# First feed-forward of a fused decoder: order of rounding casts against ternary chunks, and place of the scan's step-size products

## The chip, the cores and the metric

One Trainium2 chip, all 8 cores, one launch. Each core works on its own half of one of the four batch rows of a two-layer decoder. The time is device microseconds of the slowest core; a profiled execution of the same program gives the trace.

## The reference, cut to what matters

Six blocks are added to x one after another: self attention, cross attention, a sparse feed-forward (the first one), latent attention, a selective scan over the context, and a feed-forward with ternary weights. The change touches the kernel's stage for the first feed-forward. What is computed there is this, with work for later blocks laid beside it:

```
h = silu(x @ w_gate) * (x @ w_up)                 # 512 -> 2048
h_sparse = keep of each group of 4 the 2 largest in magnitude
x = x + h_sparse @ w_down                         # 2048 -> 512

dt = softplus(dt_low @ dt_proj_w + dt_proj_b)     # the scan's step size, used later
wq = clip(round(w / mean|w|), -1, 1)              # ternary weights of the last feed-forward, three matrices
```

## The kernel before, in words

The stage is `stage_ffn0`. It writes five instruction queues by hand: SyncE (all DMAs), GpSimd (POOL), ScalarE (ACT), VectorE (DVE) and TensorE (PE). Each queue runs in its written order, and semaphores tie them together; so the order inside a queue decides what waits behind what.

**Pieces and units.** The 2048 hidden columns are cut into 16 pieces of 128, n = 0 to 15 (`NPIECE`). Four pieces make one of four units, c = n // 4 (`M` = 4, `C0` = 4). For each piece TensorE makes the gate and the up product over 512 tokens, 24 matmuls in all (`gate_up`, lines 111 to 113; a product of float32 is split in a rounded part "hi" and its remainder "lo", `mm3`, three matmuls for one). Pieces 0 and 1 are half done in the stage before. ScalarE makes silu(n) (line 1104), VectorE multiplies it with the up product, h(n) (line 1234). The PSUM banks are double, so piece n needs h(n - 2). When a unit's four pieces are there, its selection runs: magnitudes (`h_abs`, ScalarE, line 1061), comparisons (`compare`, line 1167), two rank steps (`rank_a`, line 1176, `rank_b`, line 1183), the selection itself (`select`, line 1190), the rounding of h (`h_hi`, ScalarE, line 1068) and its remainder (`h_lo`, VectorE, line 117). Then TensorE makes the unit's down product, `down_of(c)`, 48 matmuls. The last unit's selection runs in two halves of 256 tokens (unit numbers 3 and 4 in the code); its down product takes the first half first.

**Order on TensorE:** pieces 0 to 2 (with the scan's low projection behind 1), the total of the ternary sums and the four step-size products `project_dt` (line 1326), pieces 3 to 9, down(0), pieces 10 and 11, down(1), pieces 12 to 15, down(2), down(3).

**Weights.** For each piece SyncE loads 512 KB of gate and up weights (`load_gu`, line 973, shown as down_raw in the trace) and 256 KB of down weights (line 994, shown as base), each into two buffers. ScalarE rounds them (`gate_up_hi`, line 132, two pieces ahead; `d_hi`, line 1054), GpSimd makes the remainders (line 117). The rounded gate and up weights live in a ring of 3, the down weights in two unit slots; so d_hi of a piece in unit 2 waits for down(0), and of one in unit 3 for down(1).

**Ternary chunks.** The three ternary matrices go through the stage in 24 chunks (`NCHUNK`) over 4 buffers (`NT_BUF`): SyncE loads chunk q, ScalarE scales it (line 1117), VectorE rounds and clips it in two steps (`ternary`, lines 1214 and 1216), SyncE stores it (line 984) and only then loads chunk q + 4 (line 979). `BESIDE` says how many chunks go beside each piece; ScalarE and VectorE do them right behind silu(n) and h(n). SyncE stores those of piece n - 1 behind the loads for piece n, and the loads for the next piece are behind those stores.

**Order on ScalarE for a piece:** `h_abs` of the unit before (if n begins a unit), gate_up_hi(n + 2), in units 2 and 3 at the third piece `h_hi` of the unit before, the four `softplus` at piece 3, silu(n), the chunks, d_hi(n). **Order on VectorE** around h(n): the lists `ahead`, `behind` and `beside` place the selection steps of the unit before; in units 2 and 3 compare and rank_a stand ahead of the first h, rank_b and select ahead of the second, h_lo behind the third. **GpSimd:** gate/up remainder of piece n + 2, down remainder of n, and in units 2 and 3 the scan's inputs.

Behind the last down product VectorE adds it to x, and the stage goes on with the transposes and projections for the latent attention (lines 1354, 1366).

## Time and profile before

| what | us |
| --- | --- |
| three runs: median, lowest, highest | 678.16, 677.16, 688.69 |
| the profiled execution's own time | 676.17 |
| its span, slowest core (7 and 3) | 674.1 |
| spans of the other cores | 669.1 to 673.4 |
| mean granted TensorE clock, cores 0 to 7 | 0.945 (core 7) to 0.958 |
| TensorE busy, core 7 | 590.0 (88%) |
| VectorE, ScalarE, GpSimd busy, core 7 | 493.7, 395.2, 381.3 |
| the stage on core 7 | from about 134 to 310 |

The profile is of one execution, and its times are counted from the first instruction of the core. A bracket at the end of a timeline row gives the idle time of the engine before that instruction and what released it. A granted clock of 1.00 is 2.4 GHz, of 0.50 is 1.2 GHz. All rows below are of core 7.

### The profile page before, as it was taken

The numbers are of one execution on the slowest core, as the hardware profiler recorded it, in microseconds if no ns is written. First come the engines' busy times: TensorE is split into PE (matmuls) and PEld (weight loads), VectorE is DVE, ScalarE is ACT, GpSimd is POOL, SyncE is SP. The second block draws the span as 40 slices with busy tenths as digits, with TensorE's granted clock in tenths as the row PEclk, the third lists the DMA queues.
The fourth block names the chain that finished last, engine by engine and source line by source line (L and its number), as shares of the span: only waits on it lengthen the run. The fifth ranks groups of instructions, "written<-read, shape, count | busy, mean of one in ns | idle before, by whom it ended". The sixth has DMA issues, their size and how long they took to land.

```text
span 674.1 us, 8180 instructions; the slowest of 8 cores (669.1 to 674.1 us)
## 1 busy us (share of the span) xinstructions
PE 590.0 (88%) x2634; PEld 440.1 (65%) x2634; DVE 493.7 (73%) x771; ACT 395.2 (59%) x708; POOL 381.3 (57%) x352
## 2 busy tenths in 40 slices
PE   1878899899999899895779979999999999999765
PEld 0666664677787677674567757677676868776422
DVE  2587569616989899846787877878787888885474
ACT  4476647478356545233768655767676676766324
POOL 2135563154826554025579997787979697665200
PEclk9998999997999798896798979999999999999969
DMA  8715362165717974303513434342514442217000
GB/s 248 237 59 147 111 177 74 33 199 171 202 53 216 260 184 143 116 0 69 150 32 71 106 71 106 54 107 49 99 45 75 101 55 70 56 33 257 1 0 32
DMA packets 32681, 71.91 MB, mean 107 GB/s; under 512 B 5584, under 2 KB 10960, under 8 KB 32000
## 3 DMA queue, kind: packets, MB, share of 16 engines
q1 hardware_dynamic: 32640, 71.40, 40.3%
q8 instruction: 21, 0.34, 0.2%
q14 instruction: 20, 0.16, 0.1%
HBM read 60.97 MB, written 4.92 MB: 98 GB/s over the span
## 4 chain that ended last, share of the span: by engine, by line
PE 33%; DVE 11%; issue 4%; ACT 3%; POOL 2%; DVEq 0%; ACTq 0%
PE pair_o L2235 7%; PE pair_o L2218 5%; PE pair_t L2269 3%; DVE scan_state L2082 3%; PE pair_g L111 2%; PE pair_g L113 2%; PE pair_g L112 2%; PE pair_s L111 2%; PE pair_s L113 2%; PE pair_s L112 2%; PE pair_s L2205 2%; PE pair_s L2206 2%; DVE X L2077 1%; DVE pair_nmax L2064 1%; DVE pair_qr_swapped L2042 1%
## 5 line engine op out<-in xcount | busy, mean ns | idle before, releaser
L2082 DVE TENSOR_TENSOR_SCAN scan_state<-scan_da,scan_state 128x512 f32<-128x512 f32 x64 | 101.3, 1583 | 5.9 <-POOL scan_state L1860 5.2
L1860 POOL TENSOR_TENSOR scan_state<-scan_u,scan_rows_b 128x512 f32<-128x512 f32 x64 | 99.1, 1550 | 0.8 <-DMA scan_rows_c<-bc_dram 0.8
L1874 POOL TENSOR_TENSOR scan_state<-scan_state,scan_rows_c 128x256 f32<-128x256 f32 x64 | 53.5, 836 | 49.3 <-DVE scan_state L2082 49.3
L2064 DVE TENSOR_REDUCE pair_nmax<-pair_s 128x1 f32<-128x512 f32 x64 | 43.8, 684 | 36.8 <-PE pair_s L2206 36.8
L2235 PE MATMUL pair_o<-pair_pt,pair_v 128*128 128x256 f32 x256 | 62.6, 389 | 6.4 <-DVE X L2077 6.4
L1876 POOL TENSOR_TENSOR scan_y<-scan_y,scan_state 128x256 f32<-128x256 f32 x64 | 58.1, 908 | 5.0
L2235 PEld LDWEIGHTS pair_o<-pair_pt,pair_v 128*128 128x128 f32 x256 | 48.9, 194 | 16.4 <-issue 9.1
L111 PE MATMUL bank<-ffn_xt,ffn_wgu 128*128 128x512 f32 (+1 forms) x144 | 55.0, 382 | 5.2 <-DVE ffn_h L1234 3.5
L1992 ACT COPY pair_pt<-pair_t 128x512 f32<-128x512 f32 x64 | 37.5, 585 | 35.1 <-PE pair_t L2269 35.0
L112 PE MATMUL bank<-ffn_xt,ffn_wgu 128*128 128x512 f32 (+1 forms) x144 | 54.4, 377 | 0.0
L113 PE MATMUL bank<-ffn_xt,ffn_wgu 128*128 128x512 f32 (+1 forms) x144 | 54.3, 377 | 0.0
L2218 PE MATMUL pair_o<-pair_wo,pair_ot 128*128 128x512 f32 x112 | 52.6, 592 | 0.0
L117 POOL TENSOR_TENSOR ffn_wd<-base,ffn_wd 128x512 fp32r<-128x512 f32 x16 | 23.1, 1442 | 45.8 <-ACT ffn_wd L1054 45.6
L117 POOL TENSOR_TENSOR ffn_wgu<-down_raw,ffn_wgu 128x1024 fp32r<-128x1024 f32 x14 | 37.3, 2666 | 18.2 <-ACT ffn_wgu L132 18.2
L1945 ACT ACTIVATE pair_probs<-pair_s,pair_nmax 128x512 f32<-128x512 f32 x64 | 44.0, 687 | 5.3 <-DVE pair_nmax L2064 5.1
L1941 ACT ACTIVATE scan_da<-scan_dt,scan_a_all 128x512 f32<-128x512 f32 x64 | 46.4, 726 | 0.0
L2269 PEld LDWEIGHTS pair_t<-ident,pair_probs 128*128 128x128 f32 x256 | 32.1, 142 | 18.6 <-issue 15.5
L117 POOL TENSOR_TENSOR pair_w<-base,pair_w 128x384 fp32r<-128x384 f32 (+1 forms) x31 | 37.3, 1208 | 10.7 <-ACT pair_w L1419 10.6
L2269 PE MATMUL pair_t<-ident,pair_probs 128*128 128x128 f32 x256 | 38.9, 275 | 0.0
L111 PE MATMUL pair_s<-pair_kn,pair_qn 128*128 128x512 f32 x64 | 30.8, 481 | 8.2 <-DVE pair_qn L2059 4.8
L111 PEld LDWEIGHTS bank<-ffn_xt,ffn_wgu 128*128 128x128 f32 x144 | 28.2, 196 | 13.0 <-issue 8.3
L111 PE MATMUL pair_g<-latent_cq,pair_w 128*128 128x512 f32 x72 | 30.4, 422 | 4.1 <-issue 2.2
(299 smaller groups left out, 1632.2 us busy)
## 6 DMA issues: line engine op xcount, KB each, us to landing
ternary_raw<-in_ffn_w SPq DMA_DIRECT2D x24, 352.0 KB, 5.0
down_raw<-in_ffn_w SPq DMA_DIRECT2D x16, 512.0 KB, 5.5
ternary_abs<-in_ffn_w SPq DMA_DIRECT2D x20, 352.0 KB, 5.0
base<-in_pair_w SPq DMA_DIRECT2D x8, 576.0 KB, 5.2
wq_dram<-ternary_quant SPq DMA_DIRECT2D x24, 176.0 KB, 2.7
base<-in_ffn_w SPq DMA_DIRECT2D x16, 256.0 KB, 4.7
scan_rows_b<-bc_dram SPq DMA_DIRECT2D x16, 256.0 KB, 5.2
pair_wo<-in_pair_w SPq DMA_DIRECT2D x8, 512.0 KB, 6.0
```

The lines of the kernel that those rows point to most:

```text
L111: pe.matmul(out, a[0], b[0], start=start, stop=False)
L112: pe.matmul(out, a[0], b[1], start=False, stop=False)
L113: return pe.matmul(out, a[1], b[0], start=False, stop=stop)
L117: return engine.tensor_tensor(out, full, hi.bitcast(F32), ALU.subtract)
L1860: pool.tensor_tensor(st[:, m % 3], g.u[:, ct], rows_b[:, n % NROW], ALU.mult).then_inc(s["dbu"], 1)
L1874: pool.tensor_tensor(own, own, rows_c[:, n % NROW], ALU.mult).then_inc(s["z"], 1)
L1876: pool.tensor_tensor(g.y[:, ct], g.y[:, ct], own, ALU.add).then_inc(s["y"], 1)
L2064: dve.tensor_reduce(nmax[:, q:q + 1], sc[q % 2][:], AX_X, ALU.max, negate=True).then_inc(s["nmax"], 1)
L2082: dve.tensor_tensor_scan(st[:, n % 3], da[:, n % 2], st[:, n % 3], 0.0, ALU.mult, ALU.add).then_inc(s["scan"], 1)
L2218: last = pe.matmul(out[:], ot[:, slot(r, u), cols], g.wo1[:, r % 2, u * D:(u + 1) * D], start=u == 0, stop=u == U - 1)
L2235: done = pe.matmul(out[:, cols], v[:, k, u * DV:(u + 1) * DV], pt[:, k, cols], start=k == 0, stop=k == NP - 1)
L2269: turned = pe.transpose(tb[q % 2][:, k * P:(k + 1) * P], pr_[:, q, k * P:(k + 1) * P], g.ident[:])
```

## The change

It has three parts. (1) `project_dt`: the products for column tiles 0, 1 and 2 are issued between the gate and the up half of pieces 3, 4 and 5, the fourth behind piece 5; the four softplus go from piece 3 to piece 6. (2) Order on ScalarE: d_hi(n) goes ahead of the piece's chunks; d_hi(8) goes to piece 9 (`down_pieces`, on GpSimd too), with the rounding of unit 1 (`h_hi(1)`) behind it; the magnitudes of unit 2 (`h_abs(2)`) go to piece 11, behind silu(11), and `h_hi(2)` goes ahead of silu(12). (3) Order on VectorE: `h_lo(1)` goes behind h(9); `compare(2)` goes behind h(11), ahead of the chunks of piece 11; rank_a, rank_b, select and h_lo of unit 2 all go ahead of h(12). The last two chunks are laid out as one each at pieces 14 and 15 instead of both at 14 (`BESIDE`), and ScalarE scales both at piece 14.

```diff
--- before.py
+++ after.py
@@ -957,11 +957,15 @@
             return g.wgu[:, v - C0 + 2, y].rearrange("p (j t) -> p j t", j=M)
 
 
-        BESIDE = (0, 0, 2, 2) + (0, 0, 0, 0) + (3, 3, 3, 3) + (3, 3, 2, 0)
+        BESIDE = (0, 0, 2, 2) + (0, 0, 0, 0) + (3, 3, 3, 3) + (3, 3, 1, 1)
 
         def chunks(n):
 
             return range(sum(BESIDE[:n]), sum(BESIDE[:n + 1])) if n >= 0 else ()
+
+        def down_pieces(n):
+
+            return () if n == 2 * M else (n - 1, n) if n == 2 * M + 1 else (n,)
 
         d_load = (s["wd_load0"], s["wd_load1"])
 
@@ -1031,8 +1035,10 @@
                     if n + 2 < NPIECE:
                         gate_up_lo(pool, g, n + 2)
                     c, j = n // M, n % M
-                    pool.wait_ge(s["wd_hi"], n + 1)
-                    lo_part(pool, wd[:, c % 2, j, 1], draw[:, n % 2], wd[:, c % 2, j, 0]).then_inc(s["wd_lo"], 1)
+                    for k in down_pieces(n):
+                        pool.wait_ge(s["wd_hi"], k + 1)
+                        slot = wd[:, k // M % 2, k % M]
+                        lo_part(pool, slot[:, 1], draw[:, k % 2], slot[:, 0]).then_inc(s["wd_lo"], 1)
                     if n > 2 * M:
                         if c == 2:
                             scan_inputs(j - 1)
@@ -1084,8 +1090,14 @@
                     act.wait_ge(s["dt_ps"], ct + 1)
                     act.activation(g.dt[:, ct], dt_bank[ct][:], ACT.Softplus, bias=dt_bias(g, ct)).then_inc(s["dt"], 1)
 
+                def scaled_at(n):
+
+                    if n < NPIECE - 2:
+                        return chunks(n)
+                    return [q for k in (n, n + 1) for q in chunks(k)] if n == NPIECE - 2 else ()
+
                 for c in range(C0):
-                    if c:
+                    if 0 < c < C0 - 1:
                         h_abs(c - 1)
                     for j in range(M):
                         n = M * c + j
@@ -1093,9 +1105,9 @@
                             if n + 2 >= RING:
                                 act.wait_ge(s["gu_ps"], n + 3 - RING)
                             gate_up_hi(act, g, n + 2)
-                        if c >= 2 and j == 2:
-                            h_hi(c - 1)
-                        if n == 3:
+                        if n == M * (C0 - 1):
+                            h_hi(C0 - 2)
+                        if n == M + 2:
                             for ct in range(CT):
                                 softplus(ct)
                         act.wait_ge(s["gu_ps"], n + 1)
@@ -1109,14 +1121,19 @@
                             low_in()
                             for ct in range(CT):
                                 skipped(ct)
-                        for q in chunks(n):
+                        if n == M * (C0 - 1) - 1:
+                            h_abs(C0 - 2)
+                        for k in down_pieces(n):
+                            d_hi(k)
+                        if n == 2 * M + 1:
+                            h_hi(1)
+                        for q in scaled_at(n):
 
                             act.wait_ge(t_load[q % NT_BUF], 16 * (q // NT_BUF + 1))
                             act.wait_ge(s["t_mrec"], 1)
                             weight = chunk(q)[0]
                             act.activation(traw[:, q % NT_BUF], traw[:, q % NT_BUF], ACT.Identity, bias=magic[:],
                                            scale=mrec[:, weight:weight + 1]).then_inc(s["t_scaled"], 1)
-                        d_hi(n)
                         if c == 1 and j == M - 1:
                             h_hi(0)
                 for v in (C0 - 1, C0):
@@ -1218,25 +1235,23 @@
                 dve.memset(magic[:], MAGIC)
                 dve.memset(ones[:], 1.0).then_inc(s["ones"], 1)
 
-                ahead = ((compare,), (rank_a,), (), ())
-                behind = ((), (), (rank_b,), (select, h_lo))
-                beside = ((compare, rank_a), (rank_b, select), (), ())
+                ahead = ((), (), (), ()), ((compare,), (rank_a,), (), ()), ((compare, rank_a), (rank_b, select), (), ()), (
+                    (rank_a, rank_b, select, h_lo), (), (), ())
+                behind = ((), (), (), ()), ((), (), (rank_b,), (select, h_lo)), ((), (h_lo,), (), ()), ((), (), (), ())
                 for c in range(C0):
                     for j in range(M):
-                        if c:
-                            for step in (ahead if c == 1 else beside)[j]:
-                                step(c - 1)
-                        elif j == 2:
+                        for step in ahead[c][j]:
+                            step(c - 1)
+                        if c == 0 and j == 2:
                             means()
                         dve.wait_ge(s["sg"], M * c + j + 1)
                         if c >= 2:
                             dve.wait_ge(s["h_lo"], c - 1)
                         dve.tensor_tensor(h[:, c % 2, j], sg[:, j % 2], up[j % 2][:], ALU.mult).then_inc(s["h"], 1)
-                        if c == 1:
-                            for step in behind[j]:
-                                step(0)
-                        if c >= 2 and j == 2:
-                            h_lo(c - 1)
+                        for step in behind[c][j]:
+                            step(c - 1)
+                        if c == 2 and j == M - 1:
+                            compare(2)
                         for q in chunks(M * c + j):
                             ternary(q)
                 for step in (compare, rank_a, rank_b, select):
@@ -1334,6 +1349,8 @@
                             pe.wait_ge(s["h"], n - 1)
                         for which, bank in enumerate((gp, up)):
                             done = gate_up(pe, g, n, which, bank[j % 2], slice(HALF if n < 2 else 0, NT))
+                            if which == 0 and M <= n + 1 <= M + 2:
+                                project_dt(n + 1 - M)
                         done.then_inc(s["gu_ps"], 1)
                         if n == 2 * M + 1:
                             pe.wait_ge(s["dt"], CT)
@@ -1342,8 +1359,8 @@
                             project_low()
                         if n == 2:
                             total()
-                            for ct in range(CT):
-                                project_dt(ct)
+                        if n == M + 1:
+                            project_dt(CT - 1)
                     if c > 1:
                         down_of(c - 1)
                 down_of(C0 - 1)
```

## Rows read from the trace of the kernel before

**Rows 1.** TensorE's timeline: start us, us, engine, line, operation, count [idle before, releaser]

```profile
149.65 4.28 PE L1326 MATMUL bank<-rest 16*128 16x512 f32 x8
...
174.49 0.47 PE L111 MATMUL bank<-ffn_xt,ffn_wgu 128*128 128x512 f32 x1 [1.39 <-DVE ffn_h L1234]
...
196.38 0.39 PE L111 MATMUL bank<-ffn_wd,ffn_hh 128*128 128x512 f32 x1
...
207.29 0.39 PE L111 MATMUL bank<-ffn_xt,ffn_wgu 128*128 128x512 f32 x1
...
221.60 0.79 PE L111 MATMUL bank<-ffn_wd,ffn_hh 128*128 128x512 f32 x1 [3.24 <-DVE ffn_hh L117]
...
254.04 0.47 PE L111 MATMUL bank<-ffn_xt,ffn_wgu 128*128 128x512 f32 x1 [2.07 <-DVE ffn_h L1234]
...
261.43 0.50 PE L111 MATMUL bank<-ffn_wd,ffn_hh 128*128 128x512 f32 x1
...
275.02 0.50 PE L111 MATMUL bank<-ffn_wd,ffn_wgu 128*128 128x512 f32 x1 [2.41 <-DVE ffn_wgu L117]
...
287.87 1.03 PE L1354 MATMUL bank<-ident,ffn_abs 128*128 128x128 f32 x8
```

**Rows 2.** two stretches: length, busy time (count) of each engine, PEclk, DMA share, GB/s

```profile
150.00:165.00 15.00, 15.00 (x45) 10.09 (x44) 8.69 (x11) 11.51 (x17) 6.77 (x4) 0.77 0.55 171
216.00:284.00 68.00, 60.23 (x235) 47.77 (x234) 61.45 (x90) 31.38 (x38) 29.22 (x19) 0.90 0.66 185
```

**Rows 3.** ScalarE's timeline, columns as in rows 1

```profile
154.05 1.28 ACT L1085 ACT_TABLE_LOAD   x1
155.34 2.42 ACT L1085 ACTIVATE scan_dt<-bank,ctx_small 128x512 f32<-128x512 f32 x4
...
207.55 0.62 ACT L1054 CAST ffn_wd<-base 128x512 fp32r<-128x512 f32 x1 [9.25 <-PE bank L113]
...
225.58 1.04 ACT L132 CAST ffn_wgu<-down_raw 128x1024 fp32r<-128x1024 f32 x1 [4.49 <-DMA down_raw<-in_ffn_w]
...
265.70 2.01 ACT L1061 ACTIVATE ffn_abs<-ffn_h 128x1024 f32<-128x1024 f32 x2 [3.18 <-DVE ffn_h L1234]
```

**Rows 4.** instructions on tile ffn_h: duration ns min/median/max, first and last start us, forms

```profile
L1061 ACT ACTIVATE ffn_abs<-ffn_h x5: 1044/1912/1913, 165.0 to 266.7; 128x2048 f32<-128x2048 f32 x3, 128x1024 f32<-128x1024 f32 x2
...
L1068 ACT CAST ffn_hh<-ffn_h x3: 1896/1905/1912, 190.6 to 253.4; 128x2048 fp32r<-128x2048 f32 x3
...
L117 DVE TENSOR_TENSOR ffn_hh<-ffn_h,ffn_hh x3: 2285/2292/3865, 192.5 to 259.1; 128x2048 fp32r<-128x2048 f32 x3
```

**Rows 5.** VectorE's timeline, columns as in rows 1

```profile
206.29 2.50 DVE L1190 SCALAR_TENSOR_TENSOR ffn_h<-ffn_rank,ffn_h 128x512 f32<-128x512 bf16 x4
...
234.82 6.81 DVE L1167 TENSOR_TENSOR ffn_ge<-ffn_abs 128x1536 bf16<-128x1536 f32 x3 [0.28 <-ACT ffn_abs L1061]
241.66 1.43 DVE L1176 TENSOR_TENSOR ffn_rank<-ffn_ge 128x512 bf16<-128x512 bf16 x4
...
249.34 0.75 DVE L1183 TENSOR_TENSOR ffn_rank<-ffn_rank,ffn_ge 128x512 bf16<-128x512 bf16 x2
...
253.21 0.68 DVE L1234 TENSOR_TENSOR ffn_h<-ffn_sg,bank 128x512 f32<-128x512 f32 x1
```

**Rows 6.** the sync engine's queue, issues in order of time

```profile
218.03 0.44 SPq L973 DMA_DIRECT2D down_raw<-in_ffn_w  x1
...
258.98 0.45 SPq L994 DMA_DIRECT2D base<-in_ffn_w  x1
```

**Rows 7.** DMA issues from 190 to 270 us: KB each, median us to landing

```profile
down_raw<-in_ffn_w SPq DMA_DIRECT2D x4, 512.0 KB, 7.0
...
base<-in_ffn_w SPq DMA_DIRECT2D x6, 256.0 KB, 6.0
```

**Rows 8.** VectorE's two ternary steps by source line, columns as in rows 4

```profile
L1214 DVE TENSOR_SCALAR ternary_quant<-ternary_raw x24: 514/621/2730, 151.7 to 264.2; 128x704 bf16<-128x704 f32 x24
...
L1216 DVE TENSOR_SCALAR ternary_quant<-ternary_quant x24: 343/346/2405, 153.1 to 264.7; 128x704 bf16<-128x704 bf16 x24
```

## The prediction

> **What bounds the kernel now.** I read the execution's own time and the cores' spans first: they lie close together, and I work on core 7, one of the two longest. The change touches only the first feed-forward, so the next view is TensorE's timeline there [rows 1]. The reader is to see that TensorE sets the end of this stage: from 149.65, the step-size products ahead of piece 3, to 287.87 (the first transpose behind the stage) it works almost without a break. Four stalls stand in its brackets: 1.39 before piece 6, 3.24 before the down product of unit 1, 2.07 before piece 15 and 2.41 before that of unit 3, together 9.1 us. The rest of the loss is clock. In a window of 15 us the mean granted clock was 0.77, in one of 68 us it was 0.90 [rows 2]: 15 x 0.23 + 68 x 0.10 = 10.2 us. The engine ran at 1.2 instead of 2.4 GHz behind the small step-size products and behind stalls. So 19 us is the most that this stage can return.
>
> Undisturbed a piece takes (196.38 - 174.49) / 4 = 5.47 us and a down product 207.29 - 196.38 = 10.91 us [rows 1]. Next I read ScalarE, VectorE and the DMA queue for what sets those stalls [rows 3 to 8]. Pieces are numbered n = 0 to 15, a unit is four pieces.
>
> **Step-size products apart (pieces 3 to 5).** No instruction is added: the four products keep their some 4.2 us of TensorE between pieces 2 and 3, now about 1 us each inside pieces 3, 4 and 5 and behind 5. ScalarE does the four softplus at piece 6 instead of ahead of silu(3): 2.42 us for the four and a table load of 1.28 us on either side of them [rows 3], 5.0 us. What goes is the low clock: 0.23 x 15 = 3.45 us of loss. I take 2.8, as part of the gap to full clock was in the products themselves. The 1.39 stall before piece 6 goes as well: piece 3 now ends at 149.65 + 5.47 + 1.05 = 156.2, some 5 us earlier (three products and its part at 1.2 GHz are gone), so the absolute values of unit 0, the long compare and h(4) follow in time. Counted at full clock, piece 9 ends at 149.65 + 7 x 5.47 + 4.2 = 192.2, against 196.38: 4.2 us gained. The cost: the softplus block sits ahead of silu(6). It makes silu(6), h(6), the second rank step, h(7), the selection and both roundings of unit 0 up to 3 us later against TensorE; h_lo(0) ended at 192.5 + 2.29 = 194.8 before [rows 4], a cover of 1.6 us. I charge 1.3 us of new stall at down(0) (bounds 0 and 3), so it starts at 193.5: **2.9 us gained so far**.
>
> **Roundings of unit 1 earlier.** In before, ScalarE stood 9.25 us at the down-weight cast of piece 8, which needs down(0) to be finished, with silu(9) behind it [rows 3]. After the change this cast comes behind silu(9), beside that of piece 9, and the rounding of h of unit 1 follows at once. TensorE: down(0) to 204.4, pieces 10 and 11 to 215.3. VectorE goes from h_lo(0), which ends at about 193.5 instead of 194.8, so the selection of unit 1 ends near 207.6 (206.29 + 2.50 = 208.8 before [rows 5], less 1.2). ScalarE's rounding takes 1.91 and VectorE's remainder 2.29 to 3.87 [rows 4], so it is ready at 212 to 213.5, ahead of 215.3. The 3.24 stall goes, and with it the low clock behind it (down(1) lasted from 221.60 to about 254.04 - 2.07 - 3 x 5.47 = 235.6, 14.0 us against 10.91 [rows 1]). Pieces 12 and 13 then end at 215.3 + 10.9 + 10.9 = 237.2. **TensorE would be some 9 us ahead here.** POOL gets the two down-weight remainders of pieces 8 and 9 in a row behind the gate/up remainder of piece 11; only scan inputs are queued behind them, which the scan needs much later. I cost that at nothing; if it were late, SP's transfer of the piece 10 down weights would be, with a cover of some 8 us before unit 2's product.
>
> **What is late next: unit 2.** This is the decisive step, and the reason why I don't add those 9 us to the answer. The new order on VectorE ahead of h(12) is: compare(2), three ternary chunks, rank, second rank, selection, then the remainder h_lo(2), which waits for ScalarE's h_hi(2); silu(12) too is behind h_hi(2). Before, only compare(2) and the first rank step were ahead of h(12). TensorE needs h(12) for piece 14.
>
> When does it begin? With h(11), and that is bound by the DMA: silu(11) stands behind the gate/up cast of piece 13, which waited 4.49 us for its 512 KB and ran from 225.58 to 226.62 [rows 3]. Its transfer was issued at 218.03 [rows 6], behind three stores that each wait for a ternary chunk of piece 9; landing took 7.0 us in the median there [rows 7]. Those ternary chunks now stand behind h_lo(1). From VectorE: h_lo(1) ends at 212 to 213.5, three chunks take 3 x (0.51 + 0.34) = 2.6 at the shortest; a single one took up to 2.73 + 2.41 [rows 8], and I let three take at most 6.6. So the third is done at 214.6 to 220, and I take 216.2. The issue is then at 217, silu(11) starts at 225.5, about 1 us earlier. So TensorE's lead of 6 us at this place reaches the weights of piece 13 with only 1 us of it.
>
> From h(11), done at 226.8: absolute values 1.91 [rows 4], compare 6.81 [rows 5], three chunks 3.0 (2.6 to 5), first rank 1.4, second rank and selection 253.21 - 249.34 = 3.9 [rows 5], h_hi 1.91, h_lo 2.29 [rows 4], h(12) 0.7, and 0.1 of handovers: 21.9 us, so h(12) ends at 248.7. Piece 13 ended at 237.2: **a new stall of 11.5 us before piece 14**, and piece 14 starts later than before (254.04 - 2.07 - 5.47 = 246.5). Bounds: 8 us if the transfer lands 3.5 us sooner, 15 if chunks take 5 us and the landing is late.
>
> The Trainium skill, page "SBUF — State Buffer", section "Who interferes with whom", says that VectorE operations with two inputs in SBUF, or in a two-port mode, and GpSimd exclude each other for whole instructions. The trace agrees in kind: the ternary step took 0.51 us at the least and 2.73 at the most [rows 8]. By that rule, with GpSimd idle then, the chunks here would take 2.6 and the sum would be 0.4 us less.
>
> **To the end of the stage.** Piece 14 starts behind a long idle time, so I add 1.8 us for a low clock, as piece 15 lost behind its 2.07 stall (261.43 - 254.04 = 7.39 against 5.47; bounds 0 and the 3.1 of down(1)): it ends at 255.9 to 256, piece 15 at 261.4, the same as before, where down(2) started at 261.43 [rows 1]. h(13) is no stall any more: it needs silu(13) and three chunks behind h(12), done near 253. Then the tail: before, ScalarE's absolute values of the first half of unit 3 started at 265.70, waiting for h(15) [rows 3], which stood behind h_lo(2) and two chunks. Now h_lo(2) is long done and one chunk less stands there. silu(15) and h(15) end at 262.8. The down-weight cast of piece 15 is still ahead of the absolute values and waits for its 256 KB, issued at 258.98 before [rows 6] and near 259.5 now; it lands 3 to 6 us later (6.0 was the median of such transfers [rows 7], and before it was in time for a cast ahead of 265.70). I take 264.0 for the absolute values (263.5 to 266). From there to down(3) it was 275.02 - 265.70 = 9.3 us: 273.3, against 272.2 at which down(2) ends. The stall shrinks from 2.41 to 1.1. down(3) took 287.87 - 275.02 = 12.85 with a low clock in it; I take 11.9, between this and 10.91. The stage ends at 285.2 instead of 287.87: **2.7 us less**. The later stages start from it with their own order unchanged; their transfers are issued from the weights' end on, and the first of them is needed only behind the stage's end.
>
> The profiled execution took 676.17 us with a span of 674.1, so 2.1 lie around it; it is 2.0 under the median of 678.16. By the trace the sum is 676.17 - 2.7 = 673.5; against the median 678.16 - 2.7 = 675.5, which I forecast. A measurement tells about 2% from no change, 13.6 us here.
>
> **Rivals.**
> A. *The order works out as drawn.* If the 512 KB for piece 13 land 5 us sooner than before (the three chunks in their shortest time, and a landing of 4 us instead of 7.0), h(11) ends near 221.5 and h(12) near 242.5; the stall at piece 14 is 5 us, piece 15 ends at 255, the tail has slack and ends near 277.5: 10 us less, 668. For it: 7.0 us is the median over a crowded stretch. Against: VectorE hands out the chunks, it starts unit 1 only 1.2 us earlier, and the crowd stays. If the new stall fell to 2 us besides, some 16 of the 19 us would come, 662.
> B. *The new stall decides to the other side.* The remainder of unit 2 ahead of h(12) puts the chunks of pieces 12 to 15 behind it too; each has a round trip (store, load of the chunk four on, cast). With h(12) at 252 (chunks at 5 us, landing 2 us late) piece 15 ends at 265.5 with low clock, the last three chunks end past 263, and the draw transfer of piece 15 lands at 268. Then the tail starts 3 us later than before and the stage ends 5 us later: 683. It decides from h(12) later than 250.5. For it: a late landing has cost ScalarE 4.49 us before [rows 3]. Against: one chunk less in front of h(15).
> C. *The change doesn't do what it says: spread products don't hold the clock.* Then the low clock stays behind piece 3, 2.8 us less are gained in front, but as the DMA and VectorE set h(11), only 1 to 2 reach the end: 677.
> D. *More low clock.* A stall of 3.24 was followed by a low clock that cost down(1) 3.1 us [rows 1]; if the 11.5 us of idle time brings as much again as the 1.8 us counted, it is 1.8 more: 677.3. For it: the idle time is over three times as long. Against: each of the other stalls was followed by one such stretch only. The Trainium skill, page "TensorE: Matmul & The Clock Gate", section "Why this matters for your kernels", warns that idle gaps between bursts put the engine back to its low clock; it speaks against this change, as the stall in the middle of unit 3 is new.
>
> **How the numbers follow.** My case (669 to 679) 0.56, A 0.12, B 0.16, C 0.08, D 0.08. The range takes the sums of A and B in: 667 to 683. Over 2% faster needs all of A and more, 0.05; over 2% slower needs B and another loss, 0.03; within 2% 0.92. The likeliest case gives 675.5.
>
> **What would show it.** Right: no low clock at pieces 3 and 4; no stall before piece 6 and down(1); silu(11) at 223 to 227; a stall of 8 to 15 us before piece 14, released by h(12) on VectorE behind the remainder of unit 2; no stall before piece 15; the stage's end 0 to 6 us earlier. Wrong: piece 14 waiting under 5 us, or silu(11) directly behind piece 11's end, or the first three pieces still at 1.2 GHz.

## The result, and the profile after

The changed kernel took 683.1 us (median of 6 runs, 682.0 to 686.2), the kernel before 679.2 on the same chip: a ratio of 1.0066, with a 95% interval of 1.0038 to 1.0094. I had forecast 2.7 us less than before; it takes 3.9 us more (2.6 to 6.4 by the interval). The time lies 7.6 us over my 675.5 and just past the end of my range. In runs 9, 10 and 11 some cores ran at a lower clock for part of the execution, so of these I read only the cores named and give no ratio.

The cores do not start the stage at the same moment, so I count from here on from the start of piece 2, the first product on piece 2's weights behind the scan's low projection. It starts at 143.84 on core 7 before and at 146.99 after. A stage's length is the time from there to the first transpose behind the stage [rows 1]. It was 144.0 us on core 7 before, and 144.7 on core 7 after. Over the eight cores the mean went from 141.9 (139.6 to 144.6) to 144.9 (143.8 to 147.3). So the stage itself is 3.0 us longer, and the core that I had worked on was one of the slower ones in it. Stage lengths and events, here and below, are read from one profiled execution of each kernel.

TensorE's timeline after, core 7 (start us, us, engine, line, operation, count [idle before, releaser]), for the rows that answer to [rows 1]; the first is piece 2:

```profile
146.99 0.50 PE L111 MATMUL bank<-ffn_xt,ffn_wgu 128*128 128x512 f32 x1
...
174.14 0.50 PE L111 MATMUL bank<-ffn_xt,ffn_wgu 128*128 128x512 f32 x1
...
196.04 0.39 PE L111 MATMUL bank<-ffn_wd,ffn_hh 128*128 128x512 f32 x1
...
213.69 0.47 PE L111 MATMUL bank<-ffn_xt,ffn_wgu 128*128 128x512 f32 x1 [1.11 <-DVE ffn_h L1250]
...
219.24 0.39 PE L111 MATMUL bank<-ffn_wd,ffn_hh 128*128 128x512 f32 x1
...
254.03 0.76 PE L111 MATMUL bank<-ffn_xt,ffn_wgu 128*128 128x512 f32 x1 [12.81 <-DVE ffn_h L1250]
...
267.43 0.39 PE L111 MATMUL bank<-ffn_wd,ffn_hh 128*128 128x512 f32 x1
...
280.38 0.50 PE L111 MATMUL bank<-ffn_wd,ffn_wgu 128*128 128x512 f32 x1 [1.88 <-DVE ffn_wgu L117]
...
291.67 0.60 PE L1371 MATMUL bank<-ident,ffn_abs 128*128 128x128 f32 x4
```

The reader is to see four things. The stall before piece 6 is gone (174.14 has no bracket). The 3.24 before down(1) is gone too: down(1) starts at 72.2 us behind piece 2 (219.24), against 77.8 before. In their place one stall of 12.81 stands before piece 14. And a small one of 1.11, before piece 11, waits for h(9); I had none there.

Two stretches after (length, busy time and count of each engine, PEclk, DMA share, GB/s), the first for the window of [rows 2], the second behind the long stall:

```profile
150.00:165.00 15.00, 15.00 (x62) 10.75 (x61) 7.68 (x14) 10.74 (x14) 8.81 (x6) 1.00 0.61 193
...
250.00:262.00 12.00, 7.97 (x25) 6.39 (x26) 10.90 (x10) 8.37 (x11) 8.55 (x5) 0.62 0.37 101
```

With the small step-size products spread over pieces 3 to 5 the granted clock is 1.00 where it was 0.77. Behind the stall it falls to 0.62.

What ScalarE did behind the moved waits, from down(0) to the selection of unit 2:

```profile
207.21 1.14 ACT L1060 CAST ffn_wd<-base 128x512 fp32r<-128x512 f32 x2 [7.81 <-PE bank L113]
...
212.98 1.91 ACT L1074 CAST ffn_hh<-ffn_h 128x2048 fp32r<-128x2048 f32 x1 [4.63 <-DVE ffn_h L1207]
214.79 2.71 ACT L1135 ACTIVATE ternary_raw<-ternary_raw,ternary_magic,ternary_mrec 128x704 f32<-128x704 f32 x3
217.41 1.03 ACT L132 CAST ffn_wgu<-down_raw 128x1024 fp32r<-128x1024 f32 x1
218.34 0.58 ACT L1116 ACTIVATE ffn_sg<-bank 128x512 f32<-128x512 f32 x1
...
228.98 1.05 ACT L132 CAST ffn_wgu<-down_raw 128x1024 fp32r<-128x1024 f32 x1 [4.47 <-DMA down_raw<-in_ffn_w]
229.93 0.59 ACT L1116 ACTIVATE ffn_sg<-bank 128x512 f32<-128x512 f32 x1
...
249.06 1.90 ACT L1074 CAST ffn_hh<-ffn_h 128x2048 fp32r<-128x2048 f32 x1 [11.68 <-DVE ffn_h L1207]
```

Row by row: the two down-weight casts wait 7.81 us for down(0); the rounding of unit 1 waits 4.63 us for the selection; and behind these two waits stand the three chunks of piece 9, the cast for piece 12 and silu(10) (218.34). The chunks' stores and the load for piece 13 follow from them on the sync engine's queue, and the load's issue is 5.7 us later than at 218.03 [rows 6], 2.5 us if both are counted from piece 2:

```profile
223.71 0.45 SPq L977 DMA_DIRECT2D down_raw<-in_ffn_w  x1
```

VectorE's timeline after: the selection of unit 1, its remainder h_lo(1), the first and the third chunk of piece 9, h(10), and then from the compare of unit 2 to h(12):

```profile
208.19 4.76 DVE L1207 SCALAR_TENSOR_TENSOR ffn_h<-ffn_rank,ffn_h 128x512 f32<-128x512 bf16 x4
...
214.92 2.29 DVE L117 TENSOR_TENSOR ffn_hh<-ffn_h,ffn_hh 128x2048 fp32r<-128x2048 f32 x1 [1.38 <-ACT ffn_hh L1074]
217.13 0.52 DVE L1231 TENSOR_SCALAR ternary_quant<-ternary_raw 128x704 bf16<-128x704 f32 x1
...
218.76 2.73 DVE L1231 TENSOR_SCALAR ternary_quant<-ternary_raw 128x704 bf16<-128x704 f32 x1
221.53 1.31 DVE L1233 TENSOR_SCALAR ternary_quant<-ternary_quant 128x704 bf16<-128x704 bf16 x1
222.76 0.68 DVE L1250 TENSOR_TENSOR ffn_h<-ffn_sg,bank 128x512 f32<-128x512 f32 x1
...
233.23 4.60 DVE L1184 TENSOR_TENSOR ffn_ge<-ffn_abs 128x1536 bf16<-128x1536 f32 x3 [1.99 <-ACT ffn_abs L1067]
...
238.83 1.64 DVE L1231 TENSOR_SCALAR ternary_quant<-ternary_raw 128x704 bf16<-128x704 f32 x1
240.51 2.37 DVE L1233 TENSOR_SCALAR ternary_quant<-ternary_quant 128x704 bf16<-128x704 bf16 x1
...
243.61 1.42 DVE L1193 TENSOR_TENSOR ffn_rank<-ffn_ge 128x512 bf16<-128x512 bf16 x4
...
246.53 2.50 DVE L1207 SCALAR_TENSOR_TENSOR ffn_h<-ffn_rank,ffn_h 128x512 f32<-128x512 bf16 x4
250.99 2.29 DVE L117 TENSOR_TENSOR ffn_hh<-ffn_h,ffn_hh 128x2048 fp32r<-128x2048 f32 x1 [1.96 <-ACT ffn_hh L1074]
253.20 0.68 DVE L1250 TENSOR_TENSOR ffn_h<-ffn_sg,bank 128x512 f32<-128x512 f32 x1
```

Between h_lo(1) and h(10) VectorE has no idle time. ScalarE had scaled the first chunk some 1.4 us before VectorE took it up, and silu(10) was done at 218.92, 3.8 us before h(10). So on this stretch VectorE's own queue, with the chunks behind h_lo(1), is what ends last, and not the two waits on ScalarE.

From h(11) on the chain is as drawn in the prediction: h(12) is the last of it, directly behind unit 2's remainder, and it releases piece 14. The same selection takes 2.50 us for unit 2, with GpSimd idle, and 4.76 for unit 1 (3.64 on core 2, 4.76 or 4.77 on the other seven). There GpSimd's timeline shows the two down-weight remainders in a row, for which I had charged nothing; the last two rows are what ran beside the chunks of piece 11:

```profile
207.91 3.08 POOL L117 TENSOR_TENSOR ffn_wd<-base,ffn_wd 128x512 fp32r<-128x512 f32 x2 [6.15 <-ACT ffn_wd L1060]
...
236.12 2.59 POOL L1030 TENSOR_SCALAR scan_u<-scan_u,started 128x256 f32<-128x256 f32 x1
...
240.05 2.63 POOL L117 TENSOR_TENSOR ffn_wgu<-down_raw,ffn_wgu 128x1024 fp32r<-128x1024 f32 x1
```

The Trainium skill, page "SBUF — State Buffer", section "Who interferes with whom", says that a VectorE instruction with two inputs in SBUF contends with a GpSimd instruction that reads SBUF, and calls the port pair that they share an exclusive lock. The trace agrees: 2.26 us more for the selection beside 3.08 us of GpSimd.

### The profile page after: what moved, and what is told of

It is laid out like the page before. It is cut to its first block, busy times and chain, and to the rows that moved or that the text cites. A ratio compares the mean times of both kernels' runs of the same rounds, so it can differ in the third digit from the quotient of the medians.

```text
span 681.3 us, 8178 instructions; the slowest of 8 cores (672.2 to 681.3 us)
## 1 busy us (share of the span) xinstructions
PE 585.5 (86%) x2632; PEld 436.1 (64%) x2634; DVE 490.2 (72%) x771; ACT 395.6 (58%) x708; POOL 382.5 (56%) x352
## 4 chain that ended last, share of the span: by engine, by line
PE 32%; DVE 10%; issue 4%; ACT 3%; POOL 2%; DVEq 0%; ACTq 0%
PE pair_o L2252 7%; PE pair_o L2235 5%; PE pair_t L2286 3%; DVE scan_state L2099 3%; PE pair_g L111 2%; PE pair_g L113 2%; PE pair_g L112 2%; PE pair_s L111 2%; PE pair_s L113 2%; PE pair_s L112 2%; PE pair_s L2222 2%; PE pair_s L2223 2%; DVE pair_nmax L2081 1%; DVE X L2094 1%; DVE pair_qr_swapped L2059 1%
## 5 line engine op out<-in xcount | busy, mean ns | idle before, releaser
L117 POOL TENSOR_TENSOR ffn_wgu<-down_raw,ffn_wgu 128x1024 fp32r<-128x1024 f32 x14 | 35.8, 2556 | 36.6 <-ACT ffn_wgu L132 36.6
```

What stands on the lines that cost most here:

```text
L117: return engine.tensor_tensor(out, full, hi.bitcast(F32), ALU.subtract)
```

## The experiments

All are timed against the kernel before on the same chip. "Stage" is the mean length over the cores, as above. The events are means over the cores, in us behind the start of piece 2: the end of h(10), the start of silu(11), the end of h(12).

| kernel | ratio (95%) | stage | h(10) ends | silu(11) starts | h(12) ends |
| --- | --- | --- | --- | --- | --- |
| before | 1 | 141.9 | 73.9 | 81.7 | 99.1 |
| after | 1.0066 (1.0038 to 1.0094) | 144.9 | 76.7 | 83.6 | 107.5 |
| 1 dt_only | 0.9969 (0.9953 to 0.9985) | 137.3 | 71.9 | 78.7 | 95.5 |
| 2 unit2_old | 1.0022 (0.9999 to 1.0045) | 141.4 | 77.0 | 83.6 | 100.4 |
| 3 gu13_first | 1.0069 (1.0053 to 1.0084) | 145.2 | 77.8 | 80.3 | 106.5 |
| 4 both | 0.9993 (0.9973 to 1.0013) | 138.9 | 77.0 | 78.9 | 98.8 |
| 5 unit2_only | 1.0036 (1.0001 to 1.0071) | 142.0 | 71.5 | 78.6 | 103.9 |
| 6 unit1_only | 1.0035 (1.0005 to 1.0065) | 142.1 | 76.7 | 84.1 | 101.5 |
| 7 dt_gu13 | 0.9980 (0.9957 to 1.0003) | 137.6 | 72.5 | 76.7 | 95.7 |
| 8 scan_last | 1.0172 (1.0151 to 1.0193) | 151.0 | 76.7 | 83.6 | 106.4 |
| 9 chunks9_first | cores 2 to 5 only | 138.0 | 72.0 | 78.7 | 97.3 |
| 10 dt_block | cores 2 and 3 only | 152.2 | 80.9 | 89.1 | 113.0 |
| 11 chunks9_cmp | cores 0, 1, 4, 5 only | 136.5 | 72.0 | 78.6 | 96.7 |
| 12 chunks9_cmp_again | 0.9965 (0.9947 to 0.9983) | 138.0 | 72.6 | 79.6 | 97.2 |

**1. The first part alone (dt_only).** The kernel before with the spread step-size products and the softplus at piece 6:

```diff
                             done = gate_up(pe, g, n, which, bank[j % 2], slice(HALF if n < 2 else 0, NT))
+                            if which == 0 and M <= n + 1 <= M + 2:
+                                project_dt(n + 1 - M)
...
-                        if n == 3:
+                        if n == M + 2:
                             for ct in range(CT):
                                 softplus(ct)
```

> The kernel before with the first part alone: step-size products between the halves of pieces 3 to 5, softplus at piece 6. Theory (the loss sits in unit 2 alone, the first part only gains): down(0) starts 49.0 us behind piece 2 as in the changed kernel, instead of 52.3 in the mean of the cores; the 3.3 us reach the end in part, because the DMA sets h(11): 677, 1 to 3 us under before. Rival (the softplus block at piece 6 and the split products cost something): 680 or more.

It is a little faster than before, 675.95 against 678.42, and the interval lies below 1; the stage is 4.6 us shorter. The low clock is gone, here on core 4:

```profile
150.00:165.00 15.00, 15.00 (x62) 10.75 (x61) 11.17 (x14) 11.12 (x15) 9.33 (x6) 1.00 0.57 169
```

So this part does what I forecast of it, and what it gives reaches the end. The loss is in the other two. On cores 0, 3 and 4 VectorE's selection of unit 1 took 5.8 us here too, beside a down-weight and a gate/up remainder on GpSimd, against 2.50 on the other five; the stage was 138.2 us on those three and 136.8 on the five.

**2. Unit 2's selection and rounding back (unit2_old).** The changed kernel, with the compare of unit 2 left behind h(11):

```diff
-                        if n == M * (C0 - 1):
+                        if n == M * (C0 - 1) + 2:
                             h_hi(C0 - 2)
...
-                    (rank_a, rank_b, select, h_lo), (), (), ())
-                behind = ((), (), (), ()), ((), (), (rank_b,), (select, h_lo)), ((), (h_lo,), (), ()), ((), (), (), ())
+                    (rank_a,), (rank_b, select), (), ())
+                behind = ((), (), (), ()), ((), (), (rank_b,), (select, h_lo)), ((), (h_lo,), (), ()), ((), (), (h_lo,), ())
```

> The changed kernel with unit 2's selection steps and remainder back behind h(12), h(13) and h(14) on VectorE, and its rounding back ahead of silu(14) on ScalarE; compare(2) stays behind h(11). Theory: the 12 to 13 us wait ahead of piece 14 shrinks to under 3 us, a wait of 1 to 4 us ahead of piece 15 comes back, down(2) starts near 112 us behind piece 2 instead of 120.4, and the time is 672 to 676. Rival (h(12) is late because h(11) and the chunks are late by the DMA, whatever is between): the wait ahead of piece 14 stays over 8 us and the time over 680.

h(12) is 7.1 us earlier than after, the stage 3.5 us shorter. But the wait before piece 14 is still 4.2 to 6.2 us where I expected under 3; on core 3:

```profile
247.10 0.77 PE L111 MATMUL bank<-ffn_xt,ffn_wgu 128*128 128x512 f32 x1 [5.92 <-DVE ffn_h L1250]
```

And the time, 679.62, is above the 672 to 676 that I expected. Unit 2's order is a cost, but not the only one: silu(11) is as late as in after (83.6), 4.9 us behind dt_only. Something ahead of it costs as well.

**3. The load for piece 13 sooner (gu13_first).** It goes ahead of the stores of piece 9's chunks:

```diff
-                    if 4 <= n + 2 < NPIECE:
+                    if 4 <= n + 2 < NPIECE and n != 11:
...
+                    if n == 10:
+                        load_gu(13)
```

> The changed kernel with the 512 KB load for piece 13 issued ahead of the three stores of piece 9's chunks. Theory (the chain of VectorE and ScalarE work from h(11) to h(12), 22.6 us, is most of the wait, the DMA the smaller part): silu(11) starts 5 to 8 us sooner, the wait ahead of piece 14 falls from 12.8 to 5 to 8 us, time 676 to 679. Rival (the DMA is only busy elsewhere, and what is taken out of the queue here comes back at the chunks): the wait stays over 11 us, time 682 or more.

silu(11) came 3.3 us sooner and the wait before piece 14 fell to 8.5 to 11.5 us, less than I expected of either, and the kernel took 682.58; so the stage did not get shorter (145.2). The reason: h(11) ended only 1.1 us sooner (83.8 against 84.9), and h(12) 1.0. On core 2, for one, silu(11) ended at 78.8, but VectorE was in the chunks of piece 10 until 82.1; they took 5.7 us there and 3.6 in after.

**4. Both edits (both).**

> Both edits together, the old order of unit 2 and the early load for piece 13. Theory: compare(2) starts 5 us sooner as well, so no wait over 2 us is left ahead of pieces 14 and 15; 668 to 672, faster than before by 1% or more. Rival (chunk round trips then set piece 15 and the tail): no better than the old order of unit 2 alone, 674 to 676.

Together they give 138.9, and 678.01 against 678.42, where I had expected 668 to 672: with unit 2's order back the sooner load is worth 2.5 us of stage, in after nothing. Why it is worth that here and nothing there was not taken apart.

**5. Only unit 2's order beside the first part (unit2_only), 6. only unit 1's (unit1_only).** In the one, `down_pieces(n)` is `(n,)` and unit 1's rounding and the chunks up to piece 10 stand as before; in the other, `beside`, `h_abs`, `h_hi` and `BESIDE` for unit 2 stand as before, and this of the change is kept:

```diff
+                        if n == 2 * M + 1:
+                            for k in down_pieces(n):
+                                d_hi(k)
+                            h_hi(1)
                         for q in chunks(n):
...
-                        d_hi(n)
+                        if n not in (2 * M, 2 * M + 1):
+                            d_hi(n)
...
-                        if c >= 2 and j == 2:
+                        if (c, j) in ((2, 1), (3, 2)):
                             h_lo(c - 1)
```

> The changed kernel with unit 1 and the cast order up to piece 10 as before; what is left is the first part (products apart) and the new order of unit 2 with its chunks. Theory (unit 2's order is the larger loss by itself): against the first part alone (675.95) it loses 5 to 8 us, 681 to 684, with a wait of 8 to 12 us ahead of piece 14. Rival (the loss needs the early d_hi and rounding of unit 1, which delay h(10) and h(11)): under 679.

> The first part and the new order of unit 1 alone (down-weight cast of piece 8 at piece 9, rounding and remainder of unit 1 a piece earlier, ahead of piece 9's chunks). Theory (what the earlier rounding wins at down(1), 2 to 3 us, is lost again since h(10) and h(11) come 3 to 5 us later behind it, as in the changed kernel): 675 to 679, no better than the first part alone at 675.95; down(1) starts at 72 to 73 us behind piece 2, h(11) ends at 84 to 85. Rival (the early rounding is a gain and only unit 2 loses): 672 to 674.

Each alone costs the stage some 4.7 us over dt_only (142.0 and 142.1), and both together 7.6 (144.9). unit2_only took 682.31 us, as expected, but its wait before piece 14 was 3.5 to 7.0 us and not 8 to 12; unit1_only took 682.35, above my 675 to 679. The stage took 139.2 to 148.5 us over the cores of unit1_only and 139.4 to 144.0 over those of unit2_only. The place of unit 1's loss in unit1_only, first on ScalarE, core 5 (its piece 2 starts at 144.4):

```profile
204.65 1.15 ACT L1060 CAST ffn_wd<-base 128x512 fp32r<-128x512 f32 x2 [7.82 <-PE bank L113]
...
210.41 1.91 ACT L1074 CAST ffn_hh<-ffn_h 128x2048 fp32r<-128x2048 f32 x1 [4.61 <-DVE ffn_h L1201]
212.22 2.71 ACT L1127 ACTIVATE ternary_raw<-ternary_raw,ternary_magic,ternary_mrec 128x704 f32<-128x704 f32 x3
...
215.77 0.59 ACT L1110 ACTIVATE ffn_sg<-bank 128x512 f32<-128x512 f32 x1
```

These are the two waits of after, with nothing of unit 2 changed. VectorE on the same core, h_lo(1), the first chunk of piece 9 and h(10):

```profile
212.35 2.29 DVE L117 TENSOR_TENSOR ffn_hh<-ffn_h,ffn_hh 128x2048 fp32r<-128x2048 f32 x1 [1.37 <-ACT ffn_hh L1074]
214.56 0.52 DVE L1225 TENSOR_SCALAR ternary_quant<-ternary_raw 128x704 bf16<-128x704 f32 x1
...
219.22 0.68 DVE L1245 TENSOR_TENSOR ffn_h<-ffn_sg,bank 128x512 f32<-128x512 f32 x1
```

Again VectorE is busy from h_lo(1) to h(10), while silu(10) was done at 216.36. The rounding itself came sooner, as drawn: h_lo(1) ends at 71.5 against 75.0 in dt_only. But h(10) is 4.8 us later and silu(11) 5.4.

**7. The first part with the sooner load (dt_gu13).** dt_only with the edit of 3.

> The first part alone, with the 512 KB load for piece 13 issued ahead of the stores of piece 9's chunks. Theory (h(11) is set by this load, and unit 2's chain by h(11)): silu(11) 3 to 5 us sooner, the wait ahead of piece 15 under 1.5 us, 672 to 674. Rival (the DMA gives the time back at the chunks, whose landings then end the chain): 675 to 677.

silu(11) came 2.0 us sooner, h(11) only 0.8, and the stage did not change (137.6 against 137.3; 0.9980 against 0.9969). In this surrounding the rival's number was right: the load for piece 13 is no bound by itself.

**8. GpSimd's scan inputs out of the way (scan_last).** The changed kernel, with the four scan inputs behind GpSimd's last remainder:

```diff
-                    if n > 2 * M:
-                        if c == 2:
-                            scan_inputs(j - 1)
-                        elif j == 1:
-                            scan_inputs(C0 - 1)
+                for ct in range(CT):
+                    scan_inputs(ct)
```

> The changed kernel with GpSimd's four scan-input pairs (about 11 us) behind its last weight remainder, so that GpSimd is idle beside VectorE's selection of unit 1 and the chunks of piece 11. Theory (GpSimd and VectorE hold each other up): the selection of unit 1 falls from 4.8 to about 2.5 us, the three chunks of piece 11 from 5.9 to about 3.5, the wait ahead of piece 14 from 12.8 to 9 to 11 us, time 679 to 681. Rival (their length is due to something else, such as the DMA): nothing moves, 682 to 684.

689.71 us, slower by 6 us of stage, and the waits that I had wanted to shorten hardly moved: 4.7 us for the chunks of piece 11 instead of 5.9, and 11.1 to 13.0 us before piece 14 instead of 12.0 to 13.7. First, on six of the eight cores the selection of unit 1 kept its length on VectorE, and what stood beside it on GpSimd were the down-weight remainders (core 7):

```profile
208.38 4.56 DVE L1204 SCALAR_TENSOR_TENSOR ffn_h<-ffn_rank,ffn_h 128x512 f32<-128x512 bf16 x4
```

```profile
208.12 3.07 POOL L117 TENSOR_TENSOR ffn_wd<-base,ffn_wd 128x512 fp32r<-128x512 f32 x2 [6.17 <-ACT ffn_wd L1057]
```

On cores 4 and 5 it began only 66.0 and 64.5 us behind piece 2, when these remainders were done, and took 2.49 and 2.50. So those two in a row, not the scan, lengthen it. Second, the scan's work moved beside the tail, where VectorE's selection of the last unit's first half is on the path. VectorE and then GpSimd in scan_last, core 7:

```profile
276.51 1.60 DVE L1197 TENSOR_TENSOR ffn_rank<-ffn_rank,ffn_ge 128x256 bf16<-128x256 bf16 x2
278.75 2.50 DVE L1204 SCALAR_TENSOR_TENSOR ffn_h<-ffn_rank,ffn_h 128x256 f32<-128x256 bf16 x4
...
284.24 1.21 DVE L117 TENSOR_TENSOR ffn_wgu<-ffn_h,ffn_wgu 128x1024 fp32r<-128x1024 f32 x1
```

```profile
276.67 1.29 POOL L1032 TENSOR_TENSOR scan_u<-scan_u,scan_dt 128x512 f32<-128x512 f32 x1
...
279.10 1.52 POOL L1032 TENSOR_TENSOR scan_u<-scan_u,scan_dt 128x512 f32<-128x512 f32 x1
```

and the same selection in after, core 2, where GpSimd has no such work:

```profile
279.22 1.43 DVE L1207 SCALAR_TENSOR_TENSOR ffn_h<-ffn_rank,ffn_h 128x256 f32<-128x256 bf16 x4
```

From the compare to the end of the remainder it took 13.2 us instead of 8.2, and the stall before down(3) was 6.2 to 7.7 us instead of 1.2 to 2.2.

**9. The chunks ahead of the waits (chunks9_first).** unit1_only, with the three chunks of piece 9 ahead of the two casts and the rounding on ScalarE, and ahead of the remainder on VectorE:

```diff
-                        if n == 2 * M + 1:
-                            for k in down_pieces(n):
-                                d_hi(k)
-                            h_hi(1)
                         for q in chunks(n):
...
-                        if n not in (2 * M, 2 * M + 1):
-                            d_hi(n)
+                        for k in down_pieces(n):
+                            d_hi(k)
+                        if n == 2 * M + 1:
+                            h_hi(1)
...
-                        if (c, j) in ((2, 1), (3, 2)):
+                        if c == 3 and j == 2:
                             h_lo(c - 1)
                         for q in chunks(M * c + j):
                             ternary(q)
+                        if c == 2 and j == 1:
+                            h_lo(c - 1)
```

> The first part and the new order of unit 1, but with piece 9's three chunks ahead of the down-weight casts and of the rounding and remainder of unit 1, on ScalarE and VectorE. Theory (unit 1's early rounding loses because the chunks, the cast of piece 12 and silu(10) stand behind its waits): chunks of piece 9 are done 3 to 5 us sooner than in the kernel with unit 1 alone, h(10) and h(11) come back to 72 to 74 and 79 to 82 us behind piece 2 (76.7 and 85.4 there), the time is 673 to 677 against 682.35. Rival (h(10) is late because the selection itself ends late by GpSimd's two remainders in a row): h(10) stays at 75 or later, time over 679.

On cores 2 to 5 h(10) is at 72.0 instead of 76.7, silu(11) at 78.7 instead of 84.1, and the stage takes 138.0 instead of 142.1. This is the decisive run: the remainder h_lo(1) is as early as in unit1_only (it ends at 71.4, there 71.5), only what had stood behind it stands in front, on both engines. ScalarE in it, core 4 (piece 2 at 144.2):

```profile
207.05 0.98 ACT L1123 ACTIVATE ternary_raw<-ternary_raw,ternary_magic,ternary_mrec 128x704 f32<-128x704 f32 x1 [9.67 <-DMA ternary_raw<-in_ffn_w]
...
209.22 1.12 ACT L1060 CAST ffn_wd<-base 128x512 fp32r<-128x512 f32 x2
210.25 1.91 ACT L1074 CAST ffn_hh<-ffn_h 128x2048 fp32r<-128x2048 f32 x1
...
214.34 0.59 ACT L1110 ACTIVATE ffn_sg<-bank 128x512 f32<-128x512 f32 x1
```

The casts and the rounding have no bracket any more: they lie behind the wait for a chunk's data, by the end of which down(0) is done; the selection is done at 207.80, before the rounding's turn. As the casts come later, the remainders miss the selection, which is back at 2.50 us (VectorE):

```profile
205.30 2.50 DVE L1199 SCALAR_TENSOR_TENSOR ffn_h<-ffn_rank,ffn_h 128x512 f32<-128x512 bf16 x4
```

So this run undoes two things at once, the chunks' place behind the rounding and the longer selection, and how the 4.1 us divide between them was not taken apart. The longer selection can account for up to 2.3 us of h(10) (4.76 less 2.50): nothing on the way from it over the rounding, h_lo(1) and the chunks to h(10) waits for anything else on core 5 of unit1_only.

**10. The change without its first part (dt_block).**

> The changed kernel without its first part: the four step-size products in one block ahead of piece 3, the softplus there too. Theory (the first part gains some 2 to 5 us in whatever surroundings, by the low clock behind the block and by an earlier silu(3)): 685 to 688, the low clock back at piece 3. Rival (with h(11) bound by chunks and DMA the first part is hidden): 682 to 684, as the changed kernel.

The low clock is back, on core 3:

```profile
150.00:165.00 15.00, 15.00 (x46) 10.11 (x45) 5.45 (x9) 10.98 (x15) 7.27 (x5) 0.77 0.52 177
```

The stage took 154.0 and 150.3 us on cores 2 and 3, against 144.9 after in the mean. Outside the stage these two took as long as in the other runs (piece 2 starts at 143.4 and 145.2, and 386.5 and 385.9 us follow the stage). The sign is clear; the size, 5 to 9 us, rests on two cores.

**11 and 12. A version that keeps the early compare (chunks9_cmp, run twice).** The changed kernel with unit 2's selection and rounding as in 2 and the chunks of piece 9 ahead as in 9. Its first run gives no time; cores 0, 1, 4 and 5 showed a stage of 136.5.

> All of the change but the two orders found to lose: piece 9's chunks ahead of unit 1's rounding, and unit 2's selection, rounding and remainder behind h(12), h(13), h(14) as before; compare(2) behind h(11), the casts ahead of the chunks elsewhere. Theory: piece 14 waits under 3 us, 671 to 675, level with or better than the first part alone (675.95). Rival (the casts ahead of the chunks or the early compare lose too): 677 to 680.

> The same kernel as in the run before (piece 9's chunks first, compare(2) early, unit 2's other steps as before), on another chip, for a time without disturbed dies. Its undisturbed cores had a stage of 135.1 to 138.1 us, the first part alone 137.3 in the mean and 675.95 us. Theory: 674 to 676, 0.3 to 0.7% under before, level with the first part alone. Rival (the gain over the first part, 0.8 us in the mean of four cores, is larger on the slowest core): under 673.5.

The second took 677.27 against 678.96, over the 674 to 676 that I expected: by the ratios faster than the changed kernel, a little faster than before, and level with dt_only. The stage was 138.0, dt_only had 137.3. No version tried here gave more than the first part alone; the early rounding of unit 1 behind piece 9's chunks adds nothing that could be measured.

## Why the prediction was wrong, step by step

**What held.** The four stalls, the low clock at pieces 3 and 4 and its end were right, and down(0) started at 49.0 us behind piece 2 where I had 49.7. The stall before down(1) went. The new stall before piece 14 came (12.8 us, forecast 11.5), released by h(12) behind the remainder. There was none before piece 15 either, but by luck: h(13), forecast near 253, was done at 260.80, 257.7 on the clock of before, and piece 14, started late and at a low clock, ended only 1.2 us after it.

**The step that failed: "Roundings of unit 1 earlier", and with it the times in "When does it begin?".** On core 7, with 3.15 us taken off so that piece 2 starts as in before:

| event | forecast | measured |
| --- | --- | --- |
| selection of unit 1 ends | 207.6 | 209.8 |
| h_lo(1) ends | 212 to 213.5 | 214.1 |
| third chunk of piece 9 done | 216.2 | 219.7 |
| load for piece 13 issued | 217 | 220.6 |
| silu(11) starts | 225.5 | 226.8 |
| h(12) ends | 248.7 | 250.7 |

Two terms were too small. The first is "I cost that at nothing", for GpSimd's two down-weight remainders: they fell onto VectorE's selection and made it 2.26 us longer (after, scan_last), and that went through to h_lo(1), h(9) and the chunks; the 1.11 us stall before piece 11 waits for just that. The second is the three chunks behind h_lo(1): I took some 3.5 us, they took 5.7, the third of them 4.1 (2.73 and 1.31) beside a remainder on GpSimd. Part of it came back, as piece 13's weights were used 5.3 us after their issue and in before 7.6. So silu(11) was 1.3 us late on core 7 and 1.9 in the mean.

I had the chunks behind h_lo(1), but I compared that with before alone, where it looked 1 us sooner for silu(11). What I did not ask is what they lose by standing behind the early rounding, which they don't need: without it the first part brings silu(11) 3.0 us sooner (81.7 to 78.7). Both engines now hold them until the selection is done: ScalarE behind its waits of 7.81 and 4.63 us, VectorE behind h_lo(1). Runs 1, 6 and 9 show the price: silu(11) at 78.7 without the new order of unit 1, at 84.1 with it, at 78.7 again with the chunks first; the stage 137.3, 142.1, 138.0. A part of it, up to 2.3 us of h(10), can be the longer selection. In every core of after and of unit1_only it was VectorE that took the chunks last: ScalarE had scaled the first 1.4 us before, and silu(10) was done 2.9 us or more before h(10) began.

**Unit 2's chain.** From h(11) to h(12) I had 21.9 us (the terms add up to 22.0), and it took 22.6 in the mean: the compare 4.60 instead of 6.81, the three chunks 5.9 on core 7 instead of 3.0, as GpSimd ran beside them. h(12) ended at 107.5 in the mean, forecast 104.9.

**Smaller terms.** Pieces 14 and 15 took 13.40 us on core 7 against 10.94 undisturbed, so the low clock cost 2.5 where I had taken 1.8 (my rival D had 3.6). What I wrote against D, that each other stall was followed by one such stretch, does not hold for the 1.39: behind it pieces 6 to 9 took 5.47 us each. The stall before down(3) was 1.9 instead of 1.1, and down(3) took 11.3 instead of 11.9.

**Which rival.** It was B's mechanism in its first half: h(12) past the point named, 250.5. On core 7 it ended at 253.88 - 146.99 + 143.84 = 250.7, in the mean it was 0.6 us later. I gave that 0.16. Of B's two conditions the long chunks were there; the landing was not late, but the issue was. B's second half did not come: the absolute values of unit 3 started 1.6 us later than before, not 3, and the stage of core 7 was 0.7 us longer, not 5. That B's 683 is close to the measured 683.1 is luck.

**The base.** The sum of the stage is 3.5 us too low (141.4 forecast, 144.9). Another 2.1 come from the core: I took 2.7 off core 7, whose stage was 2.1 us longer than the mean, and so counted as gain what only made core 7 like the others. Together 5.6 of the 6.6 between -2.7 and +3.9. The last 1.0 lies outside the stage, where the profiled executions differ by 1.4 in the mean (piece 2 starts at 144.5 before and 145.1 after, and behind the stage the kernel took 385.9 and 386.7), and is within the interval.

**What stays open.** The two orders cost 4.8 and 4.7 us alone, but 7.6 together, so they share some of the path; I did not take apart which. Unit 1's 4.8 us were not divided between the chunks' place and the longer selection. Nor did a run show the price of the compare's early place by itself.

## What to carry to other kernels

A step that is moved ahead in an in-order queue must be priced by everything that stands behind it until its wait is over, on each queue that gets it: here three chunks that did not need the moved rounding stood behind it on ScalarE and VectorE, and the next weights' load behind them. When an early step is still wanted, put the work that needs no such wait in front of it. Ask also what the moved work falls beside: the two remainders on GpSimd cost VectorE's selection 2.26 us. And work out a forecast on the mean over the cores, or on several of them, as one core's stage can be 2 us off.

## What the hardware showed that I had not expected

Eight small products (16 rows) in one block of 4.28 us [rows 1] left TensorE at a granted clock of 0.77 in a window of 15 us in which it was busy throughout; the same eight as pairs of 1.12 us among large ones left it at 1.00. And GpSimd's work beside VectorE's selection is paid for by VectorE for the larger part, at unit 1: 2.3 us for 3.1 us of remainders. In the tail of scan_last the scan's inputs cost it 5.0 us. The length of a stall did not set what the low clock behind it cost: 12.81 us idle were followed by a loss of 2.5 us (after), 3.24 by one of 3.1 (before, down(1)), 1.39 by none (before, pieces 6 to 9).
